# Mode weights stored with the frequencies of a channel side by side

### What is the reference?

```python
def reference(x, L0_conv_weight, L1_conv_weight_real, L1_conv_weight_imag):
    x = x + _L0_conv_ref(_gn(x), L0_conv_weight)
    x = x + _L1_conv_ref(_gn(x), L1_conv_weight_real, L1_conv_weight_imag)
    return x

def _L1_conv_ref(x, weight_real, weight_imag):
    x_ft = jnp.fft.rfft2(x, norm='ortho')
    x_crop = x_ft[:, :, :mx, :my]                              # 16 x 32 x 32 x 32, complex
    w = (weight_real[:, :, :mx, :my] + 1j * weight_imag[:, :, :mx, :my]).astype(jnp.complex64)
    out_modes = jnp.einsum('bixy,ioxy->boxy', x_crop, w)       # mixes the 32 channels at each frequency
    out_ft = jnp.zeros((Bv, OUT_C, Hv, Wv // 2 + 1), dtype=jnp.complex64)
    out_ft = out_ft.at[:, :, :mx, :my].set(out_modes)
    return jnp.fft.irfft2(out_ft, s=(Hv, Wv), norm='ortho')
```

### What was edited?

The fp16 weight tiles, high and low part, change their layout in a partition from [8 ky, 3, 32 output channels] to [3, 32 output channels, 8 ky]. The 3 are real, imaginary and negated real part. The two conversions now read and write eight ky values side by side; in the fp32 source the output channels stand 512 words apart and the ky values next to each other. The negated copies become one run of 256 values. A matmul's 64 moving columns (2 parts x 32 channels at one ky) are now 8 fp16 values, that is 16 bytes, apart, where they were side by side.

```diff
--- before.py
+++ after.py
@@ -191,8 +191,8 @@
 
         nw = KYC * 3 * C
         spare = tb[:, 0:3 * nw // 2].bitcast(F16)
-        w16h = [take([KYC, 3, C], F16) for _ in range(5)] + [
-            spare[:, n * nw:(n + 1) * nw].rearrange("p (y r o) -> p y r o", y=KYC, r=3) for n in range(3)]
+        w16h = [take([3, C, KYC], F16) for _ in range(5)] + [
+            spare[:, n * nw:(n + 1) * nw].rearrange("p (r o y) -> p r o y", r=3, o=C) for n in range(3)]
         w16 = [w16h[2 * n:2 * n + 2] for n in range(4)]
         o16 = take([2, MODES, 2, C], F16)
         omode = take([B, C, 2, G, KQ], F16)
@@ -591,7 +591,7 @@
                     for i, (xp, wp, t) in enumerate(terms):
 
                         lhs = xdiag[:, k % 2, xp, y, 1 - t:3 - t, :, :].rearrange("p r q b -> p (r q b)")
-                        mm = pe.matmul(ps_mix[k][:, y * 2 * C:(y + 1) * 2 * C], lhs, w16[k][wp][:, y, t:t + 2, :],
+                        mm = pe.matmul(ps_mix[k][:, y * 2 * C:(y + 1) * 2 * C], lhs, w16[k][wp][:, t:t + 2, :, y],
                                        start=i == 0, stop=i == len(terms) - 1)
                 mm.then_inc(s_mx, 1)
 
@@ -728,14 +728,14 @@
             def prepare(g, k):
                 m = NK * g + k
                 wait(act, s_mx, m - 3)
-                src = wraw[:, :, :, bass.ds(g * MODES + k * KYC, KYC)].rearrange("p o r y -> p r y o")
-                act.activation(w16[k][0][:, :, 0:2, :].rearrange("p y r o -> p r y o"), src, ACT.Copy,
+                src = wraw[:, :, :, bass.ds(g * MODES + k * KYC, KYC)].rearrange("p o r y -> p r o y")
+                act.activation(w16[k][0][:, 0:2, :, :], src, ACT.Copy,
                                scale=wscale[:, 0:1]).then_inc(s_wh, 1)
 
             def negate(g, k):
                 m = NK * g + k
                 act.wait_ge(s_wl, 2 * m + 2)
-                act.activation(w16[k][1][:, :, 2, :], w16[k][1][:, :, 0, :], ACT.Copy, scale=-1.0).then_inc(s_nl, 1)
+                act.activation(w16[k][1][:, 2, :, :], w16[k][1][:, 0, :, :], ACT.Copy, scale=-1.0).then_inc(s_nl, 1)
 
             def high(g, k):
                 m = NK * g + k
@@ -975,11 +975,11 @@
             def weights_low(g, k):
                 m = NK * g + k
                 dve.wait_ge(s_wh, m + 1)
-                dve.tensor_scalar(w16[k][0][:, :, 2, :], w16[k][0][:, :, 0, :], -1.0, None, ALU.mult).then_inc(s_nh, 1)
+                dve.tensor_scalar(w16[k][0][:, 2, :, :], w16[k][0][:, 0, :, :], -1.0, None, ALU.mult).then_inc(s_nh, 1)
                 for r in range(2):
                     dve.scalar_tensor_tensor(
-                        w16[k][1][:, :, r, :], wraw[:, :, r, bass.ds(g * MODES + k * KYC, KYC)].rearrange("p o y -> p y o"),
-                        wscale[:, 0:1], w16[k][0][:, :, r, :], ALU.mult, ALU.subtract).then_inc(s_wl, 1)
+                        w16[k][1][:, r, :, :], wraw[:, :, r, bass.ds(g * MODES + k * KYC, KYC)],
+                        wscale[:, 0:1], w16[k][0][:, r, :, :], ALU.mult, ALU.subtract).then_inc(s_wl, 1)
 
             def fill(g, k):
                 m = NK * g + k
```

### Where does the old version spend its time?

How to read it: one execution, slowest core, us unless ns; L and a number is a source line. 1 busy time by engine, 2 the same in 40 slices (tenths; PEclk the granted TensorE clock), 3 DMA queues, 4 the chain that set the end, 5 groups by cost and what they waited for, 6 DMA issues and landing times.

```text
span 817.9 us, 20586 instructions
## 1 busy us (share of the span) xinstructions
PE 661.6 (81%) x6195; PEld 524.1 (64%) x6195; DVE 621.4 (76%) x1930; ACT 476.9 (58%) x1110; POOL 282.9 (35%) x471
## 2 busy tenths in 40 slices
PE   6999999999999999999999945556566897777750
PEld 3778788888887788788788645556555554334320
DVE  5788788888887888888886589999997575555540
ACT  4876667666766666666667524666567564444430
POOL 0003123312321232133113445555462464544440
PEclk9999999999999999999999976986868899999995
DMA  9365675566656655655643200000000699999999
GB/s 257 102 175 168 180 185 159 160 189 179 163 161 180 175 162 166 184 155 171 180 130 116 67 5 2 1 1 0 0 0 0 88 197 197 197 197 198 197 197 174
DMA packets 178992, 110.71 MB, mean 135 GB/s; under 512 B 6537, under 2 KB 178825, under 8 KB 178953
## 3 DMA queue, kind: packets, MB, share of 16 engines
q1 hardware_dynamic: 145161, 76.68, 34.3%
q0 software_dynamic: 33792, 33.56, 25.9%
HBM read 43.10 MB, written 67.11 MB: 135 GB/s over the span
## 4 chain that ended last, share of the span: by engine, by line
PE 33%; DVE 27%; DMA 23%; issue 7%; ACT 4%; DVEq 1%; POOL 1%; SPq 1%; POOLq 0%; ACTq 0%
DMA out_dram<-wall 14%; DMA arena<-in_x_dram 8%; PE bank L523 8%; PE bank L509 6%; PE bank L545 5%; DVE stat_x L857 4%; DVE arena L990 4%; PE bank L483 4%; PE bank L552 3%; DVE arena L932 2%; DVE wpart L969 2%; DVE arena L992 2%; DVE arena L997 2%; PE bank L637 2%; ACT arena L668 2%
## 5 line engine op out<-in xcount | busy, mean ns | idle before, releaser
L683 ACT ACTIVATE arena<-bank,bias_x,rstd_x 128x128 f32<-128x128 f32 x512 | 192.7, 457 | 84.1 <-PE bank L509 83.0
L523 PE MATMUL bank<-arena 128*128 128x128 f32 x1024 | 135.5, 275 | 0.8 <-ACT arena L683 0.8
L509 PE MATMUL bank<-arena 128*128 128x128 f32 x1024 | 135.2, 275 | 0.8 <-ACT arena L668 0.8
L509 PEld LDWEIGHTS bank<-arena 128*128 128x128 f32 x1024 | 125.9, 192 | 1.4 <-ACT arena L668 1.0
L523 PEld LDWEIGHTS bank<-arena 128*128 128x128 f32 x1024 | 124.6, 192 | 1.1 <-ACT arena L683 1.0
L637 PE MATMUL bank<-wall,t 128*128 128x512 f16 x384 | 96.3, 388 | 35.4 <-DVE wall L1035 35.4
L857 DVE BATCH_NORM_STATS2 stat_x<-arena 128x6 f32<-128x128 f32 x512 | 109.0, 276 | 20.9 <-DMA arena<-in_x_dram 20.9
L937 DVE BATCH_NORM_STATS2 stat<-arena 128x6 f32<-128x128 f32 x512 | 111.7, 281 | 4.4
L442 POOL DMA_DIRECT2D out_dram<-wall x64 | 82.3, 1285 | 91.6 <-DVE wall L1041 81.4
L932 DVE TENSOR_TENSOR arena<-arena,bank 128x512 f32<-128x512 f32 x128 | 86.8, 678 | 29.0 <-PE bank L523 28.5
L333 POOL TENSOR_TENSOR mstage<-mstage,dc 32x1 f32<-32x1 f32 x15 | 2.7, 179 | 297.7 <-ACT mstage L718 297.7
(11 more groups left out here) (114 smaller groups left out, 993.9 us busy)
## 6 DMA issues: line engine op xcount, KB each, us to landing
arena<-in_x_dram SPq DMA_DIRECT2D x64, 512.0 KB, 4.4
out_dram<-arena SPq DMA_DIRECT2D x128, 256.0 KB, 2.5
out_dram<-wall POOLq DMA_DIRECT2D x64, 512.0 KB, 19.7
wall<-in_w_real_dram SPq DMA_DIRECT2D x64, 64.0 KB, 3.0
wall<-in_w_imag_dram SPq DMA_DIRECT2D x64, 64.0 KB, 2.8
tb<-in_tables_band_dram SPq DMA_DIRECT2D x1, 711.0 KB, 5.0
t<-in_tables_dram SPq DMA_DIRECT2D x1, 224.0 KB, 8.3
t<-in_tables_dram SPq DMA_DIRECT2D x1, 176.0 KB, 2.4
```

The source lines that it names most:

```text
L509: mm = pe.matmul(ps_1[j % 2][:, q * P:(q + 1) * P], xs[:, e, c, :], tband[:, 0, c, :], start=True, stop=True)
L523: mm = pe.matmul(ps_2[k][:, q * W:(q + 1) * W], v[:, k, q, :], tband[:, 1, Q * jk + q, :], start=True, stop=True)
L683: ac = act.activation(v[:, j % 2, q, :], ps_1[j % 2][:, q * P:(q + 1) * P], ACT.Identity, bias=bias_x[:, e, c:c + 1], scale=rstd_x[:, e, c ...
```

### How fast was the old version?

| | |
|---|---|
| time, median of 3 runs | 824.31 us (823.02 to 824.71) |
| the profiled execution, its own time | 819.52 us |
| its span in the trace | 817.9 us |
| busy over the span: PE / weight load | 661.6 us (81%) / 524.1 us (64%) |
| busy over the span: DVE / ACT / POOL | 621.4 us (76%) / 476.9 us (58%) / 282.9 us (35%) |

### What happened to the run time?

Run time went up by 6.9%.

| | before | after |
|---|---|---|
| time, median of 4 runs each | 823.66 us (818.63 to 824.71) | 877.60 us (875.99 to 879.57) |
| span of the profiled execution | 817.9 us | 875.4 us |
| first mix to the end of the last | 484.72 to 628.99 us | 485.52 to 687.74 us |

The ratio of after to before is 1.0692, with a 95% interval from 1.0654 to 1.0729: slower by 54 us. In the two traces the stretch of the mixes grew from 144.3 to 202.2 us, that is by 57.9 us, and the spans differ by 57.5 us. So the loss lies in this stage alone.

What follows compares the result with a forecast made beforehand. VectorE was taken to bound the mixing stage; its saving of 17 to 20 us, with TensorE's step rising to at most 4.2 us, was put at a gain of 15 us, giving 809 us, range 800 to 826 us.

Steps and rivals of the forecast that it cites:

- The limit before the change: Mixing stage: VectorE bounds it, busy 19.51 of 20 us, so its savings shorten the end almost one to one.
- The price of the stepped read: TensorE's mixing matmuls: 64 stepped columns take 37 ns, or 74 ns at twice the rate, 3.6 us a mix.
- The rival that came true: TensorE's mixing matmuls: stepped columns cost about 1.3 ns more per value, a mix 5.6 us, time about 875 us; chance 0.22.
- VectorE's own saving: Low parts of the weights on VectorE: 340 to 400 ns per 256 values instead of 663, saving 17 to 20 us.
- the quarter of a turn in each step: TensorE's transposes in the mixing stage: 0.6 us a step, added to the mix, up to 4.2 us together.

### Why the prediction of a gain was wrong

**The main cause.** A mixing matmul took 116 ns after the change, against 33 ns at full clock and 57 ns at half before, because its 64 moving columns stand 16 bytes apart. That makes 5.6 us for the 48 matmuls of a mix and, with a quarter of a turn (the transposes after every four mixes), 6.4 us a step of TensorE, where VectorE's step had been 4.6 us: 1.8 us more in each of 32 steps, 58 us, against 57.5 us between the two profiled spans and 54 us between the medians. It is shown from both sides: with the columns read side by side in the changed kernel, which leaves the result wrong, the time was 811.16 us, and with the step alone put into the kernel before it was 878.74 us; the kernel before took 819.9 us on the same chip.

**The limit before the change: right.** VectorE was busy for 19.51 of 20 us and TensorE for 10.87. But this was right for the kernel before only; after the change TensorE was busy for 20.00 of 20 us, and the saving of VectorE no longer counted.

**The price of the stepped read: the step that failed.** The prediction took it from the transposes of the turn, whose stationary operand is read in steps of 64 bytes: 74 ns for 128 values, 0.58 ns each, so 37 ns for 64 columns, or 74 ns with a margin of two, and at most 4.2 us a step on TensorE. Measured were 116 ns, 1.8 ns a column, three times that price and above the margin too, and 6.4 us a step. The stationary operand of one instruction was no measure for the moving operand of another. The Trainium skill says in "TensorE: Matmul & The Clock Gate", section "Weight-path perf modes — Fast Weight Load (FWL) and DoubleRow", that a load of 128 weights that are not fp32 can be read as four chunks in parallel; no run here shows whether that explains the shorter time of the turn.

**What the price goes by.** Thirty-two columns 16 bytes apart and 64 columns 8 bytes apart both made a mix of 3.04 us, 63 ns a matmul; 64 columns 16 bytes apart made 116 ns. So it goes with the number of 16-byte pieces that are touched, about 1.7 ns for each of the second 32, and not with columns or instructions. No step of these three is over 16 bytes, so the pieces can't be told from the length of memory that the columns reach over (512 and 1024 bytes): which of the two sets the price stays open. It is a time and not a number of TensorE cycles: 116 ns and 63 ns were measured at granted clocks of 1.00 and 0.50 alike. The Trainium skill's "SBUF — State Buffer", section "Specifications (TRN2)", says that memory lines have 16 bytes, that at least two hits in a line are needed for full bandwidth, and that each crossing to a new line has a price. The three times fit the line and the crossing. Two hits were not enough here: 8-byte steps have two columns in each line, and a matmul took 63 ns at full clock against 33 ns side by side. Whoever reads the sentence as a promise that two hits suffice has to go by the measurement.

**The rival that came true: right in its direction, and in its number partly by luck.** The prediction named it, with a chance of 0.22: if the stepped columns cost TensorE as much more per value as the stepped fp32 reads cost VectorE, 1.3 ns, the time would be 875 us. Measured were 877.60 us, and the matmul's increase is (116 - 33) / 64 = 1.3 ns a column. But VectorE's 1.3 ns, (663 - 340) / 256, rested on an instruction of 340 ns, which no run reached. Between two kernels in which TensorE bounds the stage, the step alone in the kernel before and the changed kernel, VectorE's instructions went from 616 to 442 ns, which is 0.7 ns for each of 256 values. With 0.7 ns the rival's own sum would have given a mix of 3.7 us and some 4.5 us a step on TensorE, no more than VectorE's 4.6 us, and so no loss. That the two prices have one reason is not shown.

**VectorE's own saving: right in kind, too large in size.** The prediction put 17 to 20 us on the 64 instructions that make the low parts of the weights; its own 340 to 400 ns give 16.8 to 20.7 us. In the two kernels just named they took 39.4 us with the old layout and 28.3 us with the new one: 11.1 us saved, and 442 ns each. Where VectorE bounds the stage their time depends on more than the layout. A pair took 0.87 us alone and 1.79 us where an instruction of GpSimd ran beside it, and all 64 took 42.4 us before, 34.1 us with the columns side by side and 42.1 us with the columns 8 bytes apart, though the last two kernels were both faster than the one before, by 8.7 and 6 us. That GpSimd is the reason is read from the traces, not tested. So even without any price on TensorE the gain was some 9 us (3 to 14 by the interval of the run with the columns side by side) and not 15.

**The lower clock: nothing to the mixes, something to the turns.** The granted clock was 0.50 to 0.59 in the 20 us windows from 500 to 680 us after the change, against 0.67 to 1.00 from 500 to 620 us before, though TensorE was busy without a gap. At either level a mixing matmul took 116 ns, so a higher clock would have given nothing to the mixes. A turn took 3.4 us at 0.50 and 2.4 us at 0.91, so the quarter of a turn in each step, 0.6 us in the prediction, came to 0.9 us. An estimate from these two times is 1 us for each of the seven turns that stand between mixes, some 7 us of the 54 us; no run tested it.

### What carries over to other kernels?

When a layout is turned round so that one engine reads side by side, the engine at its other end takes over the stepped read; price that read for the same operand and the same kind of access, and count the 16-byte pieces per instruction. Here 64 columns in 64 pieces cost 3.5 times their price at full clock, and 64 in 32 pieces twice. Then compare the new sum of that engine with the step of the engine that bounds the stage: with a mix of 3.0 us the stage still went by VectorE's 4.6 us a step, with 5.6 us the kernel lost 54 us. And where two engines slow each other, compare a group of instructions between kernels that the same engine bounds: the low parts showed no saving in one pair of runs and 11.1 us in another.

### What was not expected of the hardware?

- A stepped moving operand has a price in time, and not in TensorE's cycles: 116 ns a matmul at granted clocks of 1.00 and 0.50, while the same matmul with columns side by side went from 33 to 57 ns between them.
- TensorE, busy for 20.00 of 20 us with such matmuls, was granted a clock of 0.50 to 0.59 in the windows from 500 to 680 us; in the kernel before, from 440 to 460 us, it was busy for 20.00 of 20 us too and had 1.00. The busy share alone did not tell which clock it had.
- The stationary operand with a step of 64 bytes belongs to transposes of 74 ns for 128 values at a granted clock of 0.91, 0.58 ns a value, where the moving operand with a step of 16 bytes came to 1.8 ns.
